# A convolution, attention and expert-routing kernel: the order of work in the routing stage, where the tables are cleared, and where the last products stand

### What is the reference?

```python
# layer 0, for each image
c1 = conv_same(elu(x), W1, b1)                  # 3x3, 128 -> 128
a, b = split(conv_same(c1, W2, b2), 2)          # 3x3, 128 -> 256
c3 = a * sigmoid(b)
q, k, v = c3 @ Wq + bq, c3 @ Wk + bk, c3 @ Wv + bv      # widths 4, 4, 16
atten = strictly_causal_softmax(q k^T / 4) @ v
x = x + c3 + tile(atten, 8) @ W3 + b3
# layer 1, tokens t = x
t = t + attention_4_heads(layernorm(t)) @ W_proj + b_proj
h = layernorm(t)
p = softmax(h @ router_w + router_b)            # 8 experts
top_p, top_i = top_k(p, 2); top_p /= sum(top_p)
t = t + sum_k top_p[k] * (h @ expert_w[top_i[k]] + expert_b[top_i[k]])
```

### What was edited?

- TensorE: three tiles of the next image are turned before the first normalised chunk, each later one a chunk further ahead of its taps than before, and the taps of chunks 0, 1 and 2 are cut into groups of three that stand between the transposes of the normalised chunks. All router products come after the transposes of the normalised chunks.
- VectorE and ScalarE: the steps of the ELU and the copies of the sums are put in an order to match.
- GpSimd: the borders are still cleared in the routing stage; the tables of queries, keys and values (q0, k0, v0) are cleared at the start of a batch, with a semaphore of their own.
- TensorE: the last products of the second attention stand inside both branches instead of behind them.

```diff
--- before.py
+++ after.py
@@ -279,6 +279,7 @@
         s_cw = [sem(f"conv_weights_loaded{q}") for q in range(2)]
         s_xcp = sem("x_copied")
         s_border = sem("borders_zero")
+        s_table = sem("tables_zero")
         s_xT = sem("x_transposed")
         s_min = sem("min_done")
         s_eexp = sem("elu_exp_done")
@@ -478,7 +479,7 @@
             pool.memset(wqk0[:, :], 0.0).then_inc(s_zero, 1)
             pool.memset(bqk0[:, :], 0.0).then_inc(s_zero, 1)
 
-            def prepare(b):
+            def clear_borders():
 
                 for c in (c0, c1):
                     pool.memset(c[:, 0, :], 0.0)
@@ -486,24 +487,27 @@
                     pool.memset(c[:, 1:PAD - 1, 0:1], 0.0)
                     pool.memset(c[:, 1:PAD - 1, PAD - 1:PAD], 0.0).then_inc(s_border, 1)
 
-                pool.memset(q0[:, :, :].bitcast(F32), 0.0).then_inc(s_border, 1)
-                pool.memset(k0[:, :, :].bitcast(F32), 0.0).then_inc(s_border, 1)
+            def clear_tables(b):
+
+                pool.memset(q0[:, :, :].bitcast(F32), 0.0).then_inc(s_table, 1)
+                pool.memset(k0[:, :, :].bitcast(F32), 0.0).then_inc(s_table, 1)
                 pool.memset(v0[:, :, DV + 1:32], 0.0)
-                pool.memset(v0[:, :, DV:DV + 1], 1.0).then_inc(s_border, 1)
-                pool.wait_ge(s_border, b * 7 + 5)
+                pool.memset(v0[:, :, DV:DV + 1], 1.0).then_inc(s_table, 1)
+                pool.wait_ge(s_table, b * 5 + 3)
                 pool.sem_inc(s_none, 1)
 
-                pool.memset(k0[32:33, :, :].bitcast(F32), 1.0).then_inc(s_border, 1)
-                pool.wait_ge(s_border, b * 7 + 6)
-                pool.sem_inc(s_border, 1)
-
-            prepare(0)
+                pool.memset(k0[32:33, :, :].bitcast(F32), 1.0).then_inc(s_table, 1)
+                pool.wait_ge(s_table, b * 5 + 4)
+                pool.sem_inc(s_table, 1)
+
+            clear_borders()
             pool.sem_inc(s_batch, 1)
 
             def batch(b, more):
                 pool.wait_ge(s_batch, b * ENGINES + ENGINES)
                 pool.sem_inc(s_none, 1)
 
+                clear_tables(b)
                 for q in range(4):
                     pool.wait_ge(s_x[q], b * 16 + 16)
                 pool.sem_inc(s_none, 1)
@@ -537,7 +541,7 @@
                 pool.wait_ge(s_t1, b * J + J)
                 pool.sem_inc(s_none, 1)
                 if more:
-                    prepare(b + 1)
+                    clear_borders()
 
                 for j in range(J):
                     u = j % 2
@@ -569,7 +573,7 @@
             def keep_conv1(n, j):
                 act.wait_ge(s_conv1, n * J + j + 1)
                 if j == 0:
-                    act.wait_ge(s_border, n * 7 + 2)
+                    act.wait_ge(s_border, n * 2 + 2)
                 act.activation(inner(c1, j), rows(ps[:, sum_bank1(j), :]), ACT.Identity,
                                bias=b1[:, 0:1]).then_inc(s_c1, 1)
 
@@ -700,28 +704,34 @@
                     act.sem_inc(s_none, 1)
                     act.activation(work[:, 0, 0:T * E], work[:, 0, 0:T * E], ACT.Exp).then_inc(s_rexp, 1)
 
+                def next_exp(j):
+                    if more and j < J:
+                        elu_exp(b + 1, j)
+
+                def keep_next(j):
+                    if more:
+                        keep_conv1(b + 1, j)
+
                 deviations(1)
+                next_exp(0)
+                next_exp(1)
+                next_exp(2)
                 keep_normalised(1, 0)
                 keep_normalised(1, 1)
-                if more:
-                    elu_exp(b + 1, 0)
-                    elu_exp(b + 1, 1)
+                keep_next(0)
                 keep_normalised(1, 2)
-                keep_normalised(1, 3)
-                if more:
-                    keep_conv1(b + 1, 0)
-                    elu_exp(b + 1, 2)
-                for j in range(4, J):
+                next_exp(3)
+                for j in range(3, 6):
                     keep_normalised(1, j)
-                if more:
-                    keep_conv1(b + 1, 1)
-                    elu_exp(b + 1, 3)
+                keep_next(1)
+                next_exp(4)
+                keep_normalised(1, 6)
+                keep_normalised(1, 7)
+                keep_next(2)
                 router_exp()
-                if more:
-                    for j in range(2, J):
-                        keep_conv1(b + 1, j)
-                        if j + 2 < J:
-                            elu_exp(b + 1, j + 2)
+                for j in range(3, J):
+                    next_exp(j + 2)
+                    keep_next(j)
                 act.wait_ge(s_gT, b + 1)
                 act.activation(work[:, 1, :], ps[:, 2, :], ACT.Copy)
                 act.activation(psum4[:, 0, :], ps[:, 3, :], ACT.Copy).then_inc(s_gTs, 1)
@@ -770,7 +780,7 @@
 
             def elu(n, j):
                 if j == 0:
-                    dve.wait_ge(s_border, n * 7 + 1)
+                    dve.wait_ge(s_border, n * 2 + 1)
                 dve.wait_ge(s_eexp, n * J + j + 1)
                 dve.scalar_tensor_tensor(inner(c0, j), rows(c3[:, 2 + j % 2, :]), -1.0,
                                          rows(ps[:, x_bank(j), :]), ALU.add, ALU.max).then_inc(s_elu, 1)
@@ -809,7 +819,7 @@
                                       ps[:, value_bank(j), 0:CT * DV].rearrange("p (t d) -> p t d", d=DV),
                                       bv0[:, :].unsqueeze(1).broadcast_to([P, CT, DV]), ALU.add).then_inc(s_v0, 1)
 
-                dve.wait_ge(s_border, b * 7 + 7)
+                dve.wait_ge(s_table, b * 5 + 5)
                 gated(0)
                 gated(1)
                 split0(0)
@@ -1067,21 +1077,24 @@
                         elu(b + 1, j)
 
                 norm(1)
-                normalise(1, 0)
-                normalise(1, 1)
                 next_min(0)
                 next_min(1)
+                normalise(1, 0)
                 next_elu(0)
                 next_elu(1)
+                next_min(2)
+                normalise(1, 1)
+                next_elu(2)
                 normalise(1, 2)
                 normalise(1, 3)
-                next_min(2)
+                next_min(3)
                 normalise(1, 4)
+                next_elu(3)
                 normalise(1, 5)
-                next_elu(2)
                 normalise(1, 6)
                 normalise(1, 7)
-                next_min(3)
+                next_min(4)
+                next_elu(4)
 
                 dve.wait_ge(s_rl, b + 1)
                 wide = [P, T, E]
@@ -1099,7 +1112,6 @@
                                        rb[:, :].unsqueeze(1).broadcast_to(wide), ALU.add), vb)
                 step(dve.tensor_reduce(col[:, :, 0], logit, AX_X, ALU.max), vb)
                 dve.tensor_tensor(logit, logit, over(0), ALU.subtract).then_inc(s_rexpi, 1)
-                next_elu(3)
                 dve.memset(psum4[:, 1:3, :], 0.0)
                 dve.wait_ge(s_rexp, b + 1)
                 step(dve.tensor_reduce(col[:, :, 0], logit, AX_X, ALU.add), vb)
@@ -1107,13 +1119,14 @@
                 step(dve.tensor_tensor(pr, logit, over(0), ALU.mult), vb)
                 for r in range(2):
 
-                    next_min(4 + 2 * r)
+                    next_min(5 + 2 * r)
                     step(dve.tensor_reduce(col[:, :, 1 + r], pr, AX_X, ALU.max), vb)
                     step(dve.tensor_tensor(cand, pr, over(1 + r), ALU.is_equal), vb)
-                    next_elu(4 + 2 * r)
+                    next_elu(5 + 2 * r)
                     step(dve.tensor_tensor(cand, cand, desc, ALU.mult), vb)
                     step(dve.tensor_reduce(col[:, :, 3], cand, AX_X, ALU.max), vb)
-                    next_min(5 + 2 * r)
+                    if r == 0:
+                        next_min(6)
                     step(dve.tensor_tensor(cand, cand, over(3), ALU.is_equal), vb)
 
                     if r == 0:
@@ -1122,7 +1135,8 @@
                     else:
                         step(dve.tensor_tensor(cand, cand, pr, ALU.mult), vb)
                         step(dve.tensor_tensor(sel, sel, cand, ALU.add), vb)
-                    next_elu(5 + 2 * r)
+                    if r == 0:
+                        next_elu(6)
                 step(dve.tensor_tensor(col[:, :, 0], col[:, :, 1], col[:, :, 2], ALU.add), vb)
                 step(dve.reciprocal(col[:, :, 0], col[:, :, 0]), vb)
                 dve.tensor_tensor(gates[:, :, 0:E], sel, over(0), ALU.mult).then_inc(s_g, 1)
@@ -1196,17 +1210,19 @@
                     last = nc.tensor.transpose(ps[:, x_bank(j), P * i:P * i + P], xin[:, CT * j + i, :], ident)
                 last.then_inc(s_xT, 1)
 
-            def conv1(n, j):
-                pe.wait_ge(s_elu, n * J + min(j + 2, J))
-                if j == 0:
-                    pe.wait_ge(s_border, n * 7 + 2)
-                    pe.wait_ge(s_cw[0], n * 16 + 16)
-                if j >= 2:
-                    pe.wait_ge(s_c1, n * J + j - 1)
```

(71 more changed lines are left out.)

### What does the profiler show before the change?

The page is one execution under the profiler, slowest core; times in us unless marked ns, Lnnn a source line. Parts: engine busy times, 40 slices in busy tenths (PEclk is TensorE's granted clock), DMA queues, the critical chain, the costliest instruction groups (busy, mean ns, idle before and its releaser), DMA issues. The chain is left out here.

```text
span 4637.5 us, 61810 instructions
## 1 busy us (share of the span) xinstructions
PE 4223.7 (91%) x20704; PEld 1949.5 (42%) x20704; DVE 3268.5 (70%) x3958; ACT 2632.5 (57%) x3261; POOL 361.0 (8%) x272
## 2 busy tenths in 40 slices
PE   6997999997899799999689979999969997999997
PEld 3443444443444344444344434444434443444434
DVE  1365899994436589999344658999934465899996
ACT  1124788881312488888131348888813134888883
POOL 1002000001300200000130020000013002000002
PEclk9899999997999999999799999999979998999997
DMA  1002000001000200000100020000010002000000
GB/s 50 0 1 46 24 15 14 9 8 34 20 0 1 56 13 15 15 8 8 34 19 0 1 60 11 14 15 8 8 34 19 0 1 62 13 9 15 8 8 19
DMA packets 75777, 80.37 MB, mean 17 GB/s; under 512 B 12688, under 2 KB 56880, under 8 KB 75440
## 3 DMA queue, kind: packets, MB, share of 16 engines
q1 hardware_dynamic: 75440, 76.07, 6.6%
HBM read 17.30 MB, written 8.39 MB: 6 GB/s over the span
## 5 line engine op out<-in xcount | busy, mean ns | idle before, releaser
L687 ACT ACTIVATE prob<-ps 128x1024 f32<-128x1024 f32 x2048 | 1943.6, 1033 | 356.0 <-PE ps L1438 350.7
L1037 DVE TENSOR_TENSOR psums<-psums,prob 128x2048 f32<-128x2048 f32 x704 | 1605.4, 2280 | 29.0 <-ACT prob L687 2.0
L1438 PE MATMUL ps<-qst,kst 97*128 97x512 f32 x4096 | 1201.4, 423 | 26.7 <-DMA qst<-hi 20.5
L1438 PEld LDWEIGHTS ps<-qst,kst 97*128 97x128 f32 x4096 | 705.9, 190 | 795.0 <-ACT prob L687 635.4
L1448 PE MATMUL ps<-prob,v 128*32 128x512 f32 x8192 | 1018.8, 601 | 3.9 <-ACT prob L687 3.9
L1244 PE MATMUL ps<-c,w 128*128 128x512 f32 x1152 | 566.7, 612 | 29.3 <-SPq L465 28.6
L625 ACT ACTIVATE prob<-ps 128x1024 f32<-128x1024 f32 x288 | 288.9, 1023 | 490.7 <-PE ps L1293 490.4
L1033 DVE TENSOR_TENSOR psums<-prob 128x2048 f32<-128x2048 f32 x160 | 366.4, 2290 | 175.5 <-ACT prob L687 175.5
L830 DVE TENSOR_REDUCE mx<-ps 128x1 f32<-128x512 f32 x448 | 302.5, 689 | 171.0 <-PE ps L1271 168.9
L1448 PEld LDWEIGHTS ps<-prob,v 128*32 128x32 f32 x8192 | 197.4, 108 | 460.4 <-issue 344.8
L1271 PE MATMUL ps<-k,q 128*128 128x512 f32 (+2 forms) x576 | 343.9, 612 | 31.8 <-DVE mx L830 20.4
(11 more groups left out here) (153 smaller groups left out, 2917.7 us busy)
## 6 DMA issues: line engine op xcount, KB each, us to landing
kst<-prob SPq DMA_DIRECT2D x192, 128.0 KB, 2.4
qst<-hi SPq DMA_DIRECT2D x256, 64.0 KB, 2.0
prob<-in_x SPq DMA_DIRECT2D x16, 512.0 KB, 6.0
qst<-lo SPq DMA_DIRECT2D x128, 64.0 KB, 2.0
out<-work SPq DMA_DIRECT2D x32, 256.0 KB, 2.3
w<-in_L_conv_W SPq DMA_DIRECT2D x4, 1152.0 KB, 9.0
w<-in_L_conv_W SPq DMA_DIRECT2D x4, 576.0 KB, 7.6
ew<-in_L_ffn_expert_w SPq DMA_DIRECT2D x1, 512.0 KB
```

The source lines that it names most:

```text
L687: act.activation(prob[:, kt % RING, 2 * h2:2 * h2 + 2, :], ps[:, bank:bank + 2, :], ACT.Exp, scale=float(P) ** -0.5).then_inc(s_e1, 1)
L1037: dve.tensor_tensor(group, group, prob[:, kt % RING, :, :], ALU.add).then_inc(s_sum, 1)
L1438: last = mm(ps[:, bank + i, :], kst[0:97, h, P * kt:P * kt + P], qst[0:97, c % 2, h, :], start=True, stop=True)
```

### How long did it take before?

| | |
|---|---|
| median of 3 runs | 4636.37 us (4625.22 to 4640.71) |
| the profiled execution's own time | 4639.26 us |
| its span | 4637.5 us |
| TensorE busy | 4223.7 us, 91% |
| VectorE busy | 3268.5 us, 70% |
| ScalarE busy | 2632.5 us, 57% |
| GpSimd busy | 361.0 us, 8% |
| mean granted TensorE clock | 0.955 |

### What happened to the run time?

Faster: a run takes 1.7% less time than it did.

The changed kernel took 4553.82 us (median of 4, 4548.29 to 4566.18) beside 4637.38 us before (median of 4): a ratio of 0.9828, 95% interval 0.9801 to 0.9855, so 83.6 us less. The profiled execution took 4548.29 us, with a span of 4546.6 us.

The account below looks back on a forecast made before the run. TensorE's queue order between an input's last attention chunk and its expert stage was taken to bound the kernel. Three stretches of 26.5 us gave 79 us less, the last input about 4 us more: 4564 us, range 4540 to 4596.

Parts of the forecast that it names:

- The stretch after the first taps: First taps to the end of the routing stretch: 102 us becomes 84 (about 78 work, 6 slow clock and waits), 18 less.
- The chunk after a wait costs 10.27 us instead of 7.99: First-convolution taps: a chunk after a wait for the ELU often costs 10.27 us, one at full clock 7.99.
- The start: Before the first taps: next input's tiles turned first, taps start near 1075.5 instead of 1084.0, about 8.5 us less.
- The clearing: Start of the routing stage: moving the table clearing away from a 5.19 us TENSOR_SCALAR gives about 5 us back.
- The last input: Its stage has no taps and its router products are no longer slotted between transposes: about 4 us more.
- The branches: Last products of the second attention moved inside the branches: nothing to 1 us each.
- The other side: Alternating transposes and tap groups hold TensorE at half clock, four chunks cost 15.4 us: about 4654 us; chance slower 0.03.

### Why was the prediction right in direction and size, and where it was not?

**The main cause.** The kernel became 83.6 us faster (4637.38 to 4553.82), and the largest part comes from turning the next input's tiles one chunk further ahead of their taps. With that alone put into the kernel before, for five tiles, it took 53.0 us less (ratio 0.9889, 0.9871 to 0.9907), and each of the three routing stages with taps 18.0 us less, of 31.4 for the whole change. With four of these five tiles put back to their old distance in the changed kernel, each stage took 14.0 us more; the kernel took 4592.96 us beside 4645.01 before, so 52.1 us of the gain stayed. Before, TensorE reached the taps of a chunk while VectorE and ScalarE still made the last tile's ELU, 12.7 us of waits in a stage. A tile turned a chunk earlier has its ELU done under the taps between. The rest, 13.4 us in a stage, is two thirds ahead of the first taps: there GpSimd's clearing of the tables, which held VectorE up, is gone, and three tiles are turned first.

**The stretch after the first taps: 18 us less were forecast, 22.5 were measured.** The forecast took 78 us of work at full clock and 6 us for slow clock and leftover waits, 84 in all; the changed kernel needs 80.1 us from the first taps to the gates' transposes. The term that was too large is the work. By rows of the changed kernel, from one start to the next, a chunk's taps at full clock take 7.73 us (1119.66 to 1127.39), four transposes 0.43 and 32 router products 3.49. Eight chunks, thirteen groups of transposes and two of router products are then about 74.4 us, an estimate from these rows. What is left is 6.5 us in the first stage and 5.7 on the mean of three, near the 6 that were forecast: the first and the last group of three taps took 4.71 and 4.52 us where the seven between took 2.74, a chunk took 8.82, and TensorE waits 0.78 us ahead of the gates' transposes. So the work was sized 3.6 us too high, and the 26.5 us forecast in a stage were 31.4, which is why 4564 us was a little high.

**"The chunk after a wait costs 10.27 us instead of 7.99" was right for some chunks and wrong for the one that it was read from.** The chunk of 7.99 us stands behind a wait too, of 2.29 us, so a wait does not always cost clock. And with the tiles turned ahead and no wait at all in front of it, chunk 2 still took 9.59 us. It follows the router products of four chunks, 3.63 us of matmuls with 8 columns, and the granted clock fell behind them. Busy times of engines and granted clock (the PE clock is the number after the POOL entry) in that kernel:

```profile
1114.00:1118.00 4.00, 4.00 (x38) 4.00 (x37) 0.38 (x1) 0.69 (x1) 0.00 (x0) 1.00 0.00 0
1118.00:1121.00 3.00, 3.00 (x5) 1.14 (x4) 2.70 (x7) 0.42 (x1) 0.00 (x0) 0.51 0.00 0
1121.00:1124.00 3.00, 3.00 (x8) 1.36 (x7) 2.76 (x7) 0.63 (x1) 0.00 (x0) 0.92 0.00 0
```

TensorE was busy all the time, yet behind the router products it ran at about half clock (0.51 over 3 us), 1.2 GHz, before it was back near 2.4. Most of the clock that the waits cost lies at later chunks: 10.27 us became only 9.59 once the wait was gone, but 9.69 became 7.89, and the last two chunks took about 15.56 instead of 17.42. The Trainium skill, "TensorE: Matmul & The Clock Gate", "Part 1: The HAM clock gate", states that the gate is set by how busy TensorE has been lately. The later slow chunks, which lost their slowness with their waits, agree with it; the chunk behind the router products shows that busy time in a profile does not by itself keep the clock up.

**The start: first taps 8.5 us earlier were forecast, 8.9 were measured.** They come 13.70 us after the attention's last residual instead of 22.65. The forecast said that the loads of tiles and weights would then end last; the trace shows TensorE waiting 6.1 us for the tiles, 2.4 us for the ELU of the first, and 2.0 us for the weights, which end last.

**The clearing: 5 us in a stage were forecast, 7.3 were measured.** With the clearing alone moved, the kernel took 17.9 us less (ratio 0.9957, 0.9941 to 0.9974). The forecast saw the small instruction, 5.19 instead of 0.18 us, and missed that the eight normalised tiles behind it took 4.39 instead of 2.13 under one more memset. It was right not to add the clearing to the gain of the new order: put back into the changed kernel, it costs 2.7 us in a stage by the trace, only 1.3 of them ahead of the first taps, and the ratio stays 0.9828 (0.9812 to 0.9844). Waits for loads that are there in any case cover the larger part of the delay; then the ELU ends last. At the batch's top the clearing took 11.2 us (11.7 in the forecast) and delays nothing that shows: the second convolution goes on there without a gap, 33.86 us of taps.

**The last input: 4 us more were forecast and 4.2 measured, but the reason is not shown.** The forecast blamed the router products that no longer stand between the transposes. Kernels that keep them there took 36.2, 38.8, 38.9, 41.2 and 41.2 us for this stage, those with the new order 39.2, 40.4 and 40.9. The same order of work spans all of the difference, with the granted clock: in the twelve microseconds from 12 us after the residual it was 0.74 in the kernel before (36.2 us) and 0.50 in one with the same order (41.2 us). The kernel before was the fastest of its kind in this stage, and the agreement is by chance.

**The branches: nothing to 1 us was forecast, and nothing was measured** (ratio 1.0002, 0.9993 to 1.0012). The last products wait for VectorE's sum in either place.

**The other side.** Alternating transposes and tap groups could have held TensorE at half clock. They did not: with three taps between transposes seven of the nine groups took 2.74 us, the time of full clock, and the granted clock from 1080 to 1100 us was 1.00. Nor did the cut bring anything: with whole taps, and the router products of four chunks back between the transposes, the stage took 93.6 us instead of 93.8.

**What stays open.** How the other 13.4 us of the 31.4 in a stage divide is not shown. The clearing is worth 7.3 us in the kernel before and 2.7 in the changed one, so 6.1 to 10.7 us go to turning three tiles first and to the order of the other engines that belongs to it; neither was tried alone. Ahead of the first taps that is 1.7 us beside the clearing's 7.3. Behind them it is 4.4 us. In the first stage the traces show two things there, beside the kernel with only the tiles turned further ahead: a wait of 1.81 us for VectorE at the fifth normalised chunk is gone, and the router products take 7.60 us instead of 9.59.

### What carries over to other kernels?

When an in-order engine waits at each of many like steps for a short chain on other engines, start the chain one step earlier: it removes the wait (here 12.7 us in a stage) and, at some steps, a slow clock behind it (5.3 us more). Cutting the work finer on top of that brought nothing here. Clearing memory on GpSimd was not free where it held up a VectorE instruction on the critical path, and what it is worth to move depends on what else is waited for there: 7.3 us in a stage before, 2.7 us once waits for loads covered part of it.

### What did the runs show of the hardware that was not expected?

- GpSimd's memsets hold up some VectorE instructions and not others. TENSOR_SCALAR from SBUF to SBUF waited: 5.19 us instead of 0.18 for 128x32, 4.39 instead of 2.13 for eight of 128x128. BATCH_NORM_AGGREGATE took 2.22 us under the memsets and 2.22 us without them, and two TENSOR_SCALAR that read from PSUM took 1.29 us under a memset where one takes 0.69. The small TENSOR_SCALAR started at 1065.35, under the memset of q, and ended at 1070.54, with the last of the memsets that followed each other without a gap (1070.35 and 0.16 us), and not when the next of them began at 1066.46. The Trainium skill, "SBUF — State Buffer", section "Who interferes with whom", states that VectorE and GpSimd share a pair of ports as an exclusive lock, that `tensor_scalar` can enter a mode that takes it, and that the later of the two is blocked fully. The trace agrees, and shows besides that VectorE's wait can go on over the memsets behind the first.
- It does not always. In the other layer norm, where the change touches nothing, the same two steps are held, but there VectorE got in between memsets that followed each other without a gap. Timeline of the kernel before:

```profile
409.19 10.33 POOL L526 MEMSET kst<- 1x12288 f32 x1 [0.15 <-POOL prob L519]
...
416.75 2.81 DVE L899 TENSOR_SCALAR rstd<-mv 128x32 f32<-128x32 f32 x1
...
419.47 3.55 POOL L530 MEMSET qst<- 1x4096 f32 x1
...
420.48 7.30 DVE L909 TENSOR_SCALAR work<-xt,rstd,nmr 128x128 f32<-128x128 f32 x8
...
422.96 3.65 POOL L531 MEMSET kst<- 1x4096 f32 x1
```

  The first two of the eight tiles, in the view of their line from 420 to 421 us:

```profile
L909 DVE TENSOR_SCALAR work<-xt,rstd,nmr x2: 2426/2524/2621, 420.5 to 420.7; 128x128 f32<-128x128 f32 x2
```

  The small instruction takes 2.81 us and ends with the memset of 10.33 us, though the next had begun; the first two tiles end at about 423.1 us, with the memset of 3.55 us, though another had begun at 422.96. What decides between the two cases is not shown.
- TensorE's clock fell behind 8-column router products without any idle time: taps that take 7.89 us took 9.59. Not behind every run of them: with tiles 4 to 7 turned later, six tap rows between two runs of 32 took 2.82 us, the time of full clock.
- The stage of the last input, with the same order of work, took 36.2 to 41.2 us in different kernels, by the granted clock. A difference of 4 us there can't be read from one trace.
